# Opening of a GRU: clearing the odd seed ring after the first bias addition, and a small sigmoid ahead of the first seeds

## The edit

VectorE no longer begins with clearing the r and z part of the odd ring. It first copies the n part into the even ring, waits for GpSimd's first bias addition, then clears the odd ring and copies its n part. ScalarE waits for one copy ahead of its first seeds, and for the second ahead of block 1. Ahead of the first seeds it runs a sigmoid on a 128x2 piece into a new tile that nothing reads.

```diff
+    early = sb("early", [P, PC])
...
             if at == 0:
                 act.wait_ge(seed_in, 16 * B * (n + 1))
+                if n == 1:
+                    act.wait_ge(seed_n_made, len(seeds))
...
-        act.wait_ge(seed_n_made, len(seeds))
         act.wait_ge(zeroed, 3 * PARTS)
+        act.activation(early[:, :], z_triples[0][:, 0, :, 0], ACT.Sigmoid)
+        act.wait_ge(seed_n_made, 1)
         act.wait_ge(opened, 1)
         seed(0)
         seed(1)
...
-        dve.memset(seeds[1][:, :, :, 0:RZ_PART], 0.0).then_inc(odd_set, 1)
-        for ring in seeds:
+        def set_hn(ring):
+
             dve.tensor_copy(ring[:, :, :, RZ_PART:SUMS], seed_n[:, :, :].rearrange("p (o h) n -> p o h n", o=1)
                             .to_broadcast([P, BLOCK, PARTS, PC * DK])).then_inc(seed_n_made, 1)
+
+        set_hn(seeds[0])
+        dve.wait_ge(biased, 1)
+        dve.memset(seeds[1][:, :, :, 0:RZ_PART], 0.0).then_inc(odd_set, 1)
+        set_hn(seeds[1])
```

## The computation

```python
# x (16, 256, 512), cond_2048 (16, 512)
x = x + L0(x, cond_2048)              # masked self-attention, 8 heads
def cell(h, x):                       # D = 512 features
    gi = x @ W_ih + b_ih
    gh = h @ W_hh + b_hh
    r = sigmoid(i_r + h_r)
    z = sigmoid(i_z + h_z)
    n = tanh(i_n + r * h_n)
    return (1 - z) * n + z * h
x = x + scan(cell, cond_2048, x)      # 256 steps, one after the other
```

## Where the time went without the edit

| what | value |
|---|---|
| time, median of 3 runs (lowest to highest) | 948.95 us (948.3 to 949.99) |
| profiled execution, span of the slowest core (core 7) | 949.0 us |
| spans of all cores in it | 945.1 to 949.0 us |
| busy share TensorE, VectorE, ScalarE, GpSimd | 93%, 52%, 47%, 20% |
| chain of waits, by engine: TensorE, VectorE, ScalarE | 60%, 15%, 8% |
| idle time of TensorE ahead of the first step | 133.20 to 137.88 us |
| a later step, start to start | 146.54 to 149.68 us, 3.14 us |

### Its profile

One profiled execution on the slowest core, in us unless ns is written; L12 is line 12 of the kernel. 1 busy time (PEld: TensorE's weight loads), 2 busy tenths in 40 slices (PEclk: granted clock), 3 DMA queues, 4 the chain that ended last, 5 costly groups with the idle time before them and its releaser, 6 DMA issues.

```text
span 949.0 us, 42709 instructions; the slowest of 8 cores (945.1 to 949.0 us)
## 1 busy us (share of the span) xinstructions
PE 885.0 (93%) x18598; PEld 490.0 (52%) x18598; DVE 494.9 (52%) x2669; ACT 447.8 (47%) x1944; POOL 193.9 (20%) x611
## 2 busy tenths in 40 slices
PE   6598979999999999999999999999999999999997
PEld 2132355555555555555555555555555555555443
DVE  3658355555555555555555555555555555555554
ACT  1245534454444445454444545454544445444443
POOL 2478721111111111111111111111111111111111
PEclk7799989999999999999999999999999999999999
DMA  7785200000000000000000000000000000000000
GB/s 125 120 181 157 101 7 3 8 4 9 3 9 3 9 4 19 4 9 3 7 4 4 8 3 19 4 8 4 9 3 9 3 4 20 3 9 4 9 2 13
DMA packets 15919, 22.01 MB, mean 23 GB/s; under 512 B 1866, under 2 KB 12786, under 8 KB 15732
## 3 DMA queue, kind: packets, MB, share of 16 engines
q1 hardware_dynamic: 15732, 19.29, 9.1%
HBM read 9.78 MB, written 1.05 MB: 11 GB/s over the span
## 4 chain that ended last, share of the span: by engine, by line
PE 60%; DVE 15%; ACT 8%; issue 2%; POOL 0%; DMA 0%; SPq 0%; DVEq 0%; ACTq 0%
PE sums L904 57%; DVE turned_r L843 5%; ACT z_triples L816 4%; DVE states L856 4%; ACT h_triples L819 4%; DVE n_pairs L843 4%; PE gi_sum L885 2%; DVE turned_z L843 2%; POOL rz_rows L755 0%; PE y_turned L897 0%; DMA even_seeds<-rz_rows 0%; PE gi_sum L880 0%; SPq L726 0%; ACT y_rows L799 0%; ACT sums L794 0%
## 5 line engine op out<-in xcount | busy, mean ns | idle before, releaser
L904 PE MATMUL sums<-whh,states 128*2 128x192 f32 x16384 | 728.8, 327 | 36.5 <-DVE states L856 28.8
L904 PEld LDWEIGHTS sums<-whh,states 128*2 128x2 f32 x16384 | 382.0, 85 | 328.7 <-DVE states L856 141.1
L814 ACT ACTIVATE r_pairs<-turned_r 128x4 f32<-128x4 f32 x512 | 90.5, 177 | 372.0 <-DVE turned_r L843 372.0
L843 DVE STREAM_TRANSPOSE turned_r<-sums 128x64 f32<-128x64 f32 x512 | 130.9, 256 | 252.1 <-PE sums L904 252.1
L762 POOL COPY h_triples<-states 128x4 f32<-128x4 f32 x512 | 98.0, 191 | 692.2 <-DVE states L856 692.2
L856 DVE TENSOR_TENSOR_SCAN states<-z_triples,h_triples 128x12 f32<-128x12 f32 x512 | 93.3, 182 | 141.8 <-ACT h_triples L819 141.8
L843 DVE STREAM_TRANSPOSE n_pairs<-sums 128x64 f32<-128x64 f32 x512 | 134.1, 262 | 0.0
L816 ACT ACTIVATE z_triples<-turned_z 128x4 f32<-128x4 f32 x512 | 106.8, 209 | 36.2
L819 ACT ACTIVATE h_triples<-n_pre 128x8 f32<-128x8 f32 x512 | 108.0, 211 | 0.0
L843 DVE STREAM_TRANSPOSE turned_z<-sums 128x64 f32<-128x64 f32 x512 | 106.2, 207 | 0.0
L852 DVE TENSOR_TENSOR_SCAN n_pre<-r_pairs,n_pairs 128x8 f32<-128x8 f32 x512 | 89.5, 175 | 0.0
(11 more groups left out here) (80 smaller groups left out, 264.4 us busy)
## 6 DMA issues: line engine op xcount, KB each, us to landing
wih<-in_wih SPq DMA_DIRECT2D x4, 768.0 KB
whh<-in_whh SPq DMA_DIRECT2D x4, 768.0 KB
keys<-q_hi SPq DMA_DIRECT2D x12, 128.0 KB, 3.6
qrys<-q_hi SPq DMA_DIRECT2D x12, 128.0 KB, 3.7
x_proj<-in_x SPq DMA_DIRECT2D x4, 256.0 KB, 3.6
keys<-q_mid SPq DMA_DIRECT2D x8, 128.0 KB, 4.5
qrys<-q_mid SPq DMA_DIRECT2D x8, 128.0 KB, 4.8
x_res<-in_x SPq DMA_DIRECT2D x2, 512.0 KB, 7.1
```

Of the source, the lines that this page charges most:

```text
L814: act.activation(r_pairs[p][:, :, :, 1], turned_r[p][:, 0:B, :], ACT.Sigmoid).then_inc(pairs_made[p], 1)
L843: return dve.transpose(out, sums[t % 2][:, p, gate * PC * DK:gate * PC * DK + PC * DK])
L904: mm = pe.matmul(sums[t % 2][DK * j:DK * j + B, p, 0:SUMS], states[:, t, k // PC, :, k % PC, 2], whh[:, k, j, p, :], start=False, stop=(k ...
```

## Measured

The kernel now needs 0.63% less time.

The kernel now takes 943.25 us (median of 4 runs, 941.73 to 944.96), against 949.45 us for the kernel before beside it (948.3 to 949.99, 4 runs). The ratio is 0.9937, 95% interval 0.9924 to 0.995: about 6.0 us less, between 4.7 and 7.2 us. The profiled execution spans 942.7 us on its slowest core, core 1 (all cores 937.9 to 942.7).

The account below looks back on a forecast made before the run. The opening was taken as bound by a serial chain: bias addition, transfer, seeds, first recurrent matmuls. Earlier seeds 3.2 plus clock 2.2 gave 5.4 us less, 943.6 us, 8 times in 10 between 941.8 and 946.0.

Parts of the forecast that it names:

- what held the addition: Opening, GpSimd's bias addition: 4.15 us against 0.73 for a like one, the extra 3.4 us read as contention with VectorE's clearing.
- Earlier seeds: Opening, ScalarE's seeds: rows biased at about 129.4 us instead of 132.7, so seeds start some 3.2 us earlier.
- the even copy overlap the addition by some 0.2 us: Opening, VectorE's 1.16 us copy into the even ring: from 127.54 to about 128.7, overlapping GpSimd's bias addition some 0.2 us.
- The clock: TensorE's first step: wait cut from 4.7 to about 1.5 us, clock holds, matmuls about 3.1 us, 2.2 us less.
- The table load: ScalarE ahead of the seeds: 1.28 us load stays hidden, ScalarE free at about 133.9 us, level with the transfer.
- The way to no gain that the prediction feared: Opening: bias addition long by itself, odd ring ready at about 138, kernel stays 949.0 us; chance of within 0.2%: 0.05.

## Looking back

### Why the prediction was right in its time and wrong in its cause

**Main cause.** VectorE's copies of the n part into the rings keep GpSimd from running, not only while they run but already while they stand queued behind the clearing of the odd ring. Before, the even ring's copy stood queued behind the clearing of the odd ring, and GpSimd's bias addition, which everything at the opening waits for, could not run until that copy had ended: 4.15 us instead of 0.72. The change runs the even copy before the addition could start, and lets the next copy be issued only when the addition is done. With that wait alone taken out the addition took 5.44 us and the kernel 950.13 us, 1.0002 of the time before; with the clearing left at its old place and only the copies made to wait, the addition took 0.72 us and the kernel 943.08 us (one run). With the addition short the first step comes 3.42 us earlier, and TensorE's clock, which no longer falls in the wait, gives back another 2.39 us.

**The step that failed: what held the addition.** The prediction read the extra 3.4 us as contention with the 3.47 us clearing, under which the addition lay. That is wrong: where the clearing ran alone, the addition took 0.72 us in the midst of it. The sign was in the trace of the kernel before. The addition outlasted the clearing, which ended at 131.01 us, and ended at 132.67 us, 0.58 us after the even copy (130.93 plus 1.16, 132.09). The same 0.57 to 0.58 us stand between the end of the last copy and that of the addition when both copies are put ahead of the addition (127.23 and 127.81) and when the wait is left out (135.08 and 135.65). The time came out right by luck: the change puts away the copy and the clearing together. It moves the clearing, which did no harm, and with it the copy that was queued behind it.

The Trainium skill (SBUF — State Buffer, section "Who interferes with whom") says that a VectorE instruction with at most one SBUF input, outside the modes that use both of its ports, does not contend with GpSimd. The trace agrees for the clearing, with 0.72 us under it. The same section says that copies can take the port pair that both engines share, and that whoever issues first holds it for the whole instruction. The trace agrees that the copies block entirely, and the runs show from when: a pair of GpSimd copies that takes 0.31 us when free took 2.93 us under a clearing with a copy queued behind it.

**Earlier seeds: right in size.** The prediction gave 3.2 us earlier; measured 3.42 us to the first step's matmuls. The addition's end moved 3.43 us, and the first seed 3.40 us with it. The prediction also had the even copy overlap the addition by some 0.2 us, as if that were harmless. It did not overlap: the copy ended at 128.80 us and the addition began at 129.29. Where a copy did reach into the addition's time, with both copies put ahead of it, the addition took 1.22 us instead of 0.72.

**The clock: right.** The prediction held that a shorter wait of TensorE would keep its clock up, for 2.2 us. Before, TensorE idled 4.67 us ahead of the first step and its matmuls ran at 0.50 (1.2 GHz) for 5.30 us; after, it idles 1.25 us, stays at 1.00 and needs 2.78 us. From the first step to the third that is 2.39 us. It is a gain of its own: with TensorE fed zeros in the wait and nothing else changed from the kernel before, the addition still took 4.16 us and the seeds were as late, but from the first input matmul to the third step it took 17.91 to 18.02 us on seven cores, against 20.39 on the slowest core of the kernel before. On the eighth core the clock fell nonetheless, behind 1.94 us without a matmul, and it took 19.55 us; after the change, with 1.24 to 1.28 us without one, the clock held on all eight. Sum 5.81 us by the trace, 5.4 predicted, about 6.0 by the times.

**The table load: half right.** The prediction expected it to stay hidden, level with the transfer. It stayed harmless, but the load and the sigmoid are now the last to end before the first seed. Without the sigmoid the first seed comes 7.61 us after the first input matmul instead of 7.69, and the kernel takes 944.61 us (942.04 to 945.91), in the same band as with it. The early sigmoid has no part in the gain.

**The way to no gain that the prediction feared** was that the addition is long by itself. It is not: it took 0.72 to 0.73 us in every run in which no copy of VectorE ran or stood queued behind the clearing.

### What to carry to other kernels

When a GpSimd instruction is several times longer than a like one on the same engine, compare its end with the ends of VectorE's instructions: the one that it ends just behind is the one that held it, and not the one that it starts under. A wait that keeps a VectorE copy from being issued until a GpSimd instruction on the critical path is done costs nothing when VectorE has time, and here it is worth some 6 us. A wait that lets TensorE idle for several microseconds (here 4.67) may cost twice, once as the wait and once as slow matmuls behind it, so price both.

### What the runs showed that was not expected

- A queued copy holds GpSimd off before it starts: in front of a 3.47 us clearing with a copy behind it, the bias addition took 5.44 us; with nothing queued behind that clearing, 0.72 us. How deep in VectorE's queue a copy may stand for this, no run here shows.
- A copy queued behind another copy did not hold GpSimd off, and here GpSimd held VectorE. In the kernel before, the odd copy stood behind the even one; yet the bias addition, which had waited since 128.52 us, ran as soon as the even copy had ended, and the odd copy reads 1.75 us where it reads 1.16 after the change. GpSimd's next small copy then waited in turn, until the odd copy ended at 133.76 us. This looks as if a copy asks for its turn only once it is the next in VectorE's line, and as if turns go in the order of asking; no run was made for it.

```profile
132.01 1.75 DVE L838 COPY odd_seeds<-seed_n 128x2048 f32<-128x2048 f32 x1
132.62 1.31 POOL L762 COPY h_triples<-states 128x4 f32<-128x4 f32 x2
```

- GpSimd's blocked time shows as busy time of its instruction: two copies of 4 elements per partition read 5.57 us after the change, 0.31 us where nothing held them. A busy GpSimd may be a waiting one.
- VectorE's clearing of 4096 elements reads 3.47 us whether or not GpSimd works under it, and after the change its row starts 0.93 us behind the end of the bias addition that it waits for (130.94 and 130.01), while the transfer that waits for the same signal is issued at 130.04. What happens in that time, no run shows.
